# Moving half of a layer 1 step between two halves of layer 2, and filling three waits of TensorE with unread products

## The chip, the cores and the metric

The kernel runs on one core of a Trainium2 chip. Its time is the device time of one execution in microseconds (us); a kernel is given by the median of its runs. Five engines work side by side, each through its own list of instructions in order: TensorE (PE; its weight loads are PEld), VectorE (DVE), ScalarE (ACT), GpSimd (POOL) and SyncE (SP). They meet only at semaphores: an engine waits until a counter has reached a value, and what stands behind the wait in its list waits too.

## The reference, cut to what matters

A graph network and a feed-forward block, twice, on 256 nodes of 512 features and 8192 edges with 64 attributes each:

```
edge_index = stack([src, dst])
x = x + L0_gnn(layernorm(x), edge_index, w, b)      # normalised adjacency @ (x @ w) + b
x = x + L0_ffn(layernorm(x))                        # bit fields read from x and written back as one-hots
x = x + L1_gnn(layernorm(x), edge_index, edge_attr) # below
x = x + L1_ffn(layernorm(x))                        # 64 experts, the top 2 per node
```

The third line has most of the work. With z the normalised x and mish(t) = t * tanh(softplus(t)):

```
h   = mish(concat(z[src], z[dst], edge_attr) @ W1 + b1)   # layer 1, per edge
m   = mish(h @ W2 + b2)                                   # layer 2, per edge
agg = segment_sum(m, dst)                                 # sum of the messages
u   = mish(concat(z, agg) @ W3 + b3)
out = layernorm(z + u @ W4 + b4)
```

The last line takes tok, the normalised x after the graph network. It computes gates = the softmax of tok @ Wg cut to its two largest, and for every expert relu(tok @ W1e + b1e) @ W2e + b2e weighted by its gate.

## The kernel before, in words

**Precision.** Each float32 operand is held as two fp32r parts, hi and lo, and a product is the sum of three: hi·hi, hi·lo, lo·hi. ScalarE makes hi, VectorE makes lo.

**Stages.** First the adjacency matrix, x @ w0 and the convolution, with the transposes of the edge attributes (`ea_raw_part` and `ea_low_part`, groups g = 0 to 7, lines 787 and 809) put into TensorE's list wherever it has room. They leave through ScalarE as eaT. Then VectorE computes x2 and z. TensorE transposes z (line 774) and multiplies it with the two parts of W1 (line 897) into xs and xd, one row per node. SyncE stores both as tables, and GpSimd gathers from them (line 447) the rows of 512 edges at a time into `edge_rows`, with two buffers.

**The edge loop.** The edges come in 16 groups s of 512. Layer 1 of a group has two halves of 256 features. A half (`layer1(s, parity, half)`) is, for each of its two feature tiles, two products of the edge attributes with w1c (line 920) and eight transposes of the gathered rows (line 934) that add into the same PSUM bank. Groups 0 and 1 use banks of their own; group 0 takes its rows by one-hot products instead of a gather (line 927). The gather of group s waits until the two layer 1 halves of group s - 2 are done. Layer 2 of a group (`layer2(s, parity, half)`, line 953) has two halves of 256 edges, each 24 products of 128x512. Its first half writes pc, and its second half too, except that of group 0, which writes pg. `sum_half` (line 965) adds the messages of the group before into pg.

The activation mish is spread over ScalarE (exp, square, ln, exp, copy to hi) and VectorE (cap, square, the last product, lo). VectorE adds the bias of layer 2 into `pre` (`with_bias`, line 1401). A half of layer 2 waits for the lo part of layer 1 of its group, and from group 1 on for the `pre` of the half before it, since that frees the bank. The second half of group 0 waits instead until VectorE has read layer 1 of group 1 out of pg.

The order is written out by hand. On TensorE it is: layer 1 of groups 0 and 1, the first half of layer 1 of group 2, then `step(0)`, `step(1)`, ten steps in a loop, three more. A step is layer 2 first half, sum, layer 2 second half, sum, layer 1 of group s + 2. `step(0, first=True)` has no sums, and only the second half of layer 1, as the first stands ahead of it.

**After the loop.** The last group in four quarters (lines 1015, 1023), the update u (lines 1036, 1071) and u @ W4 (line 1085, out of the tiles uT and w4). VectorE takes the result from pg through two layer norms, chunk by chunk of 128 nodes, into `tok` (line 1589), with GpSimd doing the inverse roots. TensorE waits for it, transposes it into pc (line 774); ScalarE makes tokT_hi, VectorE tokT (line 1594) and tokT_lo. Then come the logits (line 1101, 16 products of 128x64), `hidden(0)` (line 1113, 24 products of 128x512), the transpose of the gates, `hidden(1)`, and the loop over eight groups of eight experts (`hidden` into pb or pa, `expert_out`, line 1137).

Of the kernel before, what the change touches and what calls it, by code (L numbers as in the profile page):

```python
# [14 lines left out]
P = 128  # L15
# [5 lines left out]
def gnn_ffn_stack(nc, x, src, dst, edge_attr, w0, b0, w1, b1, w2, b2, w3, b3, w4, b4, gamma1, beta1,  # L21
# [20 lines left out]
    with ExitStack() as ctx:  # L42
# [7 lines left out]
        def sb(name, shape, dt):  # L50
            size = 4 if dt in (F32, F32R, I32, U32) else 2
            for n in shape[1:]:
                size *= n
            t = nc.alloc_sbuf_tensor_at(name, shape, dt, offset=cursor[0])
            cursor[0] += (size + 31) // 32 * 32
            return t
# [53 lines left out]
        y0_hi = sb("y0_hi", [P, NC, D], F32R)  # L110
# [11 lines left out]
        adj = sb("adj", [P, NC, N], F32R)  # L122
# [61 lines left out]
        w4_hi = sb("w4_hi", [P, DC, D], F32R)  # L184
# [49 lines left out]
        pa, pb, pc, pg = (ctx.enter_context(nc.psum_tensor(n, [P, 2, 512], F32)) for n in ("pa", "pb", "pc", "pg"))  # L234
        l1_ps = (pb, pa)

        def l1_banks(s, half):


            return ((pa, pb), (pg, pa))[s][half] if isinstance(s, int) and s < 2 else l1_ps[half]  # L240
# [3 lines left out]
        def ea_bank(g, part):  # L244
            return (pg if g in (3, 5) else pb)[:, part, :]
# [4 lines left out]
        def l2_banks(s, half):  # L250
            return pg if isinstance(s, int) and (s, half) == (0, 1) else pc
# [520 lines left out]
        def _(pe):  # L772
            def transposed(dest, source, rows_in):
                return pe.transpose(dest, source, ident[0:rows_in, 0:rows_in])  # L774
# [10 lines left out]
            def ea_transposes(g, part, stop):  # L785
                for j in range(4):
                    last = pe.matmul(ea_bank(g, part)[:, j * P:(j + 1) * P], ea_rows(g // 2)[:, g % 2, j].rearrange("p h a -> p (h a)"),
                                     ident[:, :], start=j == 0, stop=stop and j == 3, is_transpose=True)
                return last

            def ea_raw_part(g):
                c = g // 2
                pe.wait_ge(ld_ea[c], 64)
                if g in bank_users:

                    pe.wait_ge(ea_hi_ready, 2 * bank_users[g])
                ea_transposes(g, 0, True).then_inc(eaT_ps, 1)

            def ea_low_part(g):
                if g == 0:  # L800
                    pe.wait_ge(minus_ready, 1)
                elif g in bank_users:

                    pe.wait_ge(eaT_ready, 2 * bank_users[g])
                ea_transposes(g, 1, False)
                for half in range(2):

                    pe.wait_ge(ea_hi_ready, 2 * g + half + 1)
                    last = pe.matmul(ea_bank(g, 1), minus_eye[0:EA, half, :], eaT[0:EA, bass.ts(2 * g + half, 4 * P)],
                                     start=False, stop=half == 1)  # L810
                last.then_inc(ea_lo_ps, 1)

            def count(c, parity, start, stop):
                for t in range(CT):
                    if t % (CT // 2) == 0:

                        pe.wait_ge(onehots, 2 * c + t // (CT // 2) + 1)
                    for k in range(NC):
                        last = pe.matmul(pa[:, k, 0:N], oh_s[:, parity, t, k * P:(k + 1) * P], oh_d[:, parity, t, :],
                                         start=start and t == 0, stop=stop and t == CT - 1)  # L820
                last.then_inc(counted, 1)
# [42 lines left out]
            for k in range(NC):  # L864
                pe.wait_ge(y0_lo_ready, k + 1)
                for n in range(NC):
                    for part in (y0_hi, y0_lo):
                        last = pe.matmul(pa[:, n, :], adj[:, k, n * P:(n + 1) * P], part[:, k, :],
                                         start=k == 0 and part is y0_hi, stop=k == NC - 1 and part is y0_lo)
            last.then_inc(conv_ps, 1)  # L870
            ea_low_part(2)
            for g in (4, 5, 6):
                ea_raw_part(g)
                ea_low_part(g - 1)
            ea_low_part(6)

# [7 lines left out]
            for g, dest in enumerate((pa, pg)):  # L884
# [5 lines left out]
                for n in range(NC):  # L890
# [4 lines left out]
                    for k in range(DC):  # L895
                        for a, b in ((zT_hi, w1_hi), (zT_hi, w1_lo), (zT_lo, w1_hi)):
                            last = pe.matmul(dest[:, n, :], a[:, k, at], b[:, g, k, :],  # L897
                                             start=k == 0 and a is zT_hi and b is w1_hi, stop=k == DC - 1 and a is zT_lo)
# [5 lines left out]
            def layer1(s, parity, half, first=False):  # L904
                if isinstance(s, int) and s == 1:

                    pe.wait_ge(*((xw_lo, 2 * NC), (l1["y"], 1))[half])
                elif isinstance(s, int) and s == 2:

                    pe.wait_ge(l1["y"], (2, 4)[half])  # L910
                elif not first:

                    pe.wait_ge(l1["y"], 2 * s + half - 1)
                both_parts = eaT[:, bass.ts(s, SE)]
                for j in range(2):
                    c = 2 * half + j
                    cols = slice(c * P, (c + 1) * P)
                    dest = l1_banks(s, half)[:, j, :]
                    for w in (w1c_hi, w1c_lo):
                        pe.matmul(dest, w[:, cols], both_parts, start=w is w1c_hi, stop=False)  # L920
                    if first:
                        for n, (part, which, k) in enumerate((part, which, k) for which, parts in enumerate(((xs_hi, xs_lo), (xd_hi, xd_lo)))
                                                             for k in range(NC) for part in parts):
                            if half == 0 and j == 0 and part in (xs_hi, xd_hi):

                                pe.wait_ge(xw_lo, NC * which + k + 1)
                            last = pe.matmul(dest, part[:, k, cols], ohT[:, which, k, :], start=False, stop=n == 4 * NC - 1)
                        continue
                    if half == 0 and j == 0:

                        pe.wait_ge(both_rows[parity], 16 * TPS * (s - parity) + 32 * TPS * parity)
                    for which in range(2):
                        for t in range(TPS):
                            last = pe.matmul(dest[:, t * P:(t + 1) * P], edge_rows[:, parity, which, t, cols], ident[:, :], start=False,  # L934
                                             stop=which == 1 and t == TPS - 1, is_transpose=True)
                last.then_inc(l1["psum"], 1)

            def layer2(s, parity, half, first=False):

                pe.wait_ge(l1["lo"], 2 * s + 2)  # L940
                if first and half == 1:

                    pe.wait_ge(l1["y"], 3)
                dest = l2_banks(s, half)
                for j in range(2):
                    if not first:

                        pe.wait_ge(l2["pre"], 4 * s + 2 * half + j - 1)
                    at = slice((2 * half + j) * P, (2 * half + j + 1) * P)
                    n = 0  # L950
                    for k in range(DC):
                        for a, b in ((h_hi, w2_hi), (h_hi, w2_lo), (h_lo, w2_hi)):
                            last = pe.matmul(dest[:, j, :], a[:, parity, k, at], b[:, k, :], start=n == 0, stop=n == 3 * DC - 1)  # L953
                            n += 1
                last.then_inc(l2["psum"], 1)
# [14 lines left out]
            def sum_messages(s, parity, first=False):  # L970
                for half in range(2):
                    sum_half(s, parity, half, first)


            def step(s, parity, more=True, first=False, second=False):
                layer2(s, parity, 0, first)
                if not first and not second:
                    sum_half(s - 1, 1 - parity, 0)
                layer2(s, parity, 1, first)
                if not first and not second:  # L980
                    sum_half(s - 1, 1 - parity, 1)
                if second:
                    sum_messages(s - 1, 1 - parity, first=True)
                if more:
                    if not first:
                        layer1(s + 2, parity, 0)
                    layer1(s + 2, parity, 1)
# [7 lines left out]
            layer1(0, 0, 1, True)  # L995
            layer1(1, 1, 0)
            layer1(1, 1, 1)
            layer1(2, 0, 0)

            pe.wait_ge(w_lo_ready, 2)  # L1000
            step(0, 0, first=True)
# [66 lines left out]
            for c in range(DC):  # L1068
                for k in range(DC):
                    for a, b in ((w3b_hi, aggT_hi), (w3b_lo, aggT_hi), (w3b_hi, aggT_lo)):  # L1070
                        last = pe.matmul(uT_ps(c), a[:, k, c * P:(c + 1) * P], b[:, k, :], start=False,
                                         stop=k == DC - 1 and b is aggT_lo)
# [8 lines left out]
            for k in range(DC):  # L1081
                pe.wait_ge(u_lo, k + 1)
                for n in range(NC):
                    for a, b in ((uT_hi, w4_hi), (uT_hi, w4_lo), (uT_lo, w4_hi)):
                        last = pe.matmul(pg[:, n, :], a[:, k, n * P:(n + 1) * P], b[:, k, :],
                                         start=False, stop=k == DC - 1 and a is uT_lo)
                    if k == DC - 1:
                        last.then_inc(out4_ps, 1)


            for n in range(NC):
                pe.wait_ge(tok_ready, n + 1)
                for k in range(DC):
                    last = transposed(pc[:, n, k * P:(k + 1) * P], tok[:, n, k::DC], P)
                last.then_inc(tokT_ps, 1)
# [610 lines left out]
```

## Time and profile before

| | us |
|---|---|
| median of 3 runs | 553.72 |
| lowest and highest | 553.27, 555.93 |
| the profiled execution | 558.49 |
| its span, first to last instruction | 556.7 |
| TensorE busy | 514.8 |
| VectorE, ScalarE, GpSimd busy | 444.6, 382.5, 170.7 |
| mean granted TensorE clock | 0.962 of full speed |

A time in a row is measured from the start of the span. A product of 128x512 shows 0.39 us in a row though the next one starts 0.23 us after it, because matmuls overlap; so work on TensorE is priced by the distance of starts or by the rows of the chain, which hold no overlap. The granted clock is 1.00 at 2.4 GHz and 0.50 at 1.2 GHz; a value between is a stretch in which it changed.

### The profile page before, as it was taken

To read this page: it belongs to the slowest core of one execution; us is meant where nothing else is said; L and a number is where in the kernel's file an instruction comes from. 1 tells how busy PE (TensorE), PEld (TensorE's weight loads), DVE (VectorE), ACT (ScalarE), POOL (GpSimd) and SP (SyncE) were. 2 spreads that over 40 slices of the span, in tenths; PEclk is the share of its full clock that TensorE was granted. 3 is DMA by queue.
4 is the path that set the end of the run, shared out by engine and by line. 5 is a ranking of instruction groups with operands and counts; after the bars stand their busy time and mean duration, and the time that the engine had idled before them with its cause. 6 is when DMAs were issued, how large, how long until landed. Compare 5 with 4: busy or idle time off the path is not lost.

```text
span 556.7 us, 7172 instructions
## 1 busy us (share of the span) xinstructions
PE 514.8 (92%) x2561; PEld 422.1 (76%) x2561; DVE 444.6 (80%) x706; ACT 382.5 (69%) x407; POOL 170.7 (31%) x148
## 2 busy tenths in 40 slices
PE   4988986989999999999999999999898399999995
PEld 2765765868888888888888888888776277888884
DVE  7977556389789988988988998898887868765675
ACT  1478546299789989999998999999885414333430
POOL 2023388361553563574465456100000200000001
PEclk9997897889999999999999999999999769999999
DMA  8930165331422432342342243106008835555301
GB/s 229 297 84 2 38 191 173 127 113 40 151 75 83 145 105 72 125 132 62 108 151 70 88 144 95 57 1 245 1 0 261 270 94 152 189 171 196 124 1 39
DMA packets 38703, 65.42 MB, mean 118 GB/s; under 512 B 11348, under 2 KB 19800, under 8 KB 38680
## 3 DMA queue, kind: packets, MB, share of 16 engines
q1 hardware_dynamic: 29080, 33.66, 19.5%
q0 software_dynamic: 9600, 31.46, 18.8%
q8 instruction: 13, 0.21, 0.2%
q14 instruction: 10, 0.08, 0.1%
HBM read 63.54 MB, written 1.57 MB: 117 GB/s over the span
## 4 chain that ended last, share of the span: by engine, by line
PE 76%; DVE 11%; ACT 4%; issue 4%; POOL 3%; DMA 1%; DVEq 0%; SPq 0%; POOLq 0%
PE pc L953 27%; PE pg L965 9%; PE pg L1137 8%; PE pb L934 5%; PE pb L1113 4%; PE pa L934 4%; PE pa L1113 4%; POOL edge_rows L447 3%; PE pb L920 2%; PE pa L920 2%; PE pc L774 2%; PE pa L897 1%; DVE oh_d L1216 1%; DVE oh_s L1216 1%; PE pb L1015 1%
## 5 line engine op out<-in xcount | busy, mean ns | idle before, releaser
L447 POOL DMA_INDIRECT edge_rows<-xs_rows,idx_rows x60 | 83.7, 1395 | 123.0 <-PE pa L934 98.9
L953 PE MATMUL pc<-w_hi,h_hi 128*128 128x512 f32 x232 | 92.9, 400 | 2.4 <-DVE pre L1401 2.4
L953 PE MATMUL pc<-w_hi,h_lo 128*128 128x512 f32 x232 | 91.2, 393 | 0.0
L953 PE MATMUL pc<-w_lo,h_hi 128*128 128x512 f32 x232 | 91.0, 392 | 0.0
L580 ACT ACTIVATE t<-t 128x1024 f32<-128x1024 f32 x62 | 65.6, 1058 | 14.6 <-DVE t L1361 13.6
L447 POOL DMA_INDIRECT edge_rows<-xd_rows,idx_rows x60 | 65.6, 1094 | 18.3 <-issue 18.3
L582 ACT ACTIVATE t<-t 128x1024 f32<-128x1024 f32 x62 | 65.8, 1061 | 2.0
L467 POOL TENSOR_TENSOR rstd<-var_eps,minus_half 128x1 f32<-128x1 f32 x6 | 4.9, 810 | 197.9 <-DVE var_eps L1568 197.9
L953 PEld LDWEIGHTS pc<-w_hi,h_hi 128*128 128x128 f32 x232 | 44.3, 191 | 11.4 <-issue 2.8
L1401 DVE TENSOR_TENSOR pre<-pc,b_rows 128x512 f32<-128x512 f32 x58 | 37.2, 683 | 18.7 <-PE pc L953 18.7
L953 PEld LDWEIGHTS pc<-w_hi,h_lo 128*128 128x128 f32 x232 | 44.0, 190 | 9.4
L953 PEld LDWEIGHTS pc<-w_lo,h_hi 128*128 128x128 f32 x232 | 44.2, 191 | 8.7
L1367 DVE SCALAR_TENSOR_TENSOR t<-t,pre 128x1024 f32<-128x1024 f32 x30 | 36.6, 1220 | 14.9 <-ACT t L582 14.9
L1357 DVE TENSOR_SCALAR t<-t 128x1024 f32<-128x1024 f32 x62 | 43.8, 707 | 4.7 <-ACT t L557 4.5
L965 PE MATMUL pg<-m_lo,ohd 128*128 128x512 f32 x120 | 46.7, 390 | 0.0
L965 PE MATMUL pg<-m_hi,ohd 128*128 128x512 f32 x120 | 46.7, 389 | 0.0
L569 ACT ACTIVATE t<-pre 128x1024 f32<-128x1024 f32 x30 | 31.6, 1053 | 19.0 <-DVE pre L1401 19.0
L1392 DVE TENSOR_TENSOR m_lo<-t,m_hi 128x1024 fp32r<-128x1024 f32 x30 | 36.7, 1223 | 6.5 <-ACT m_hi L596 6.5
L1361 DVE SCALAR_TENSOR_TENSOR t<-t 128x1024 f32<-128x1024 f32 x32 | 39.2, 1225 | 1.1
L1387 DVE TENSOR_TENSOR h_lo<-t,h_hi 128x1024 fp32r<-128x1024 f32 x32 | 37.7, 1217 | 1.1 <-ACT h_hi L589 1.1
L596 ACT ACTIVATE m_hi<-t 128x1024 fp32r<-128x1024 f32 x30 | 31.8, 1061 | 6.9 <-DVE t L1367 6.1
L751 ACT ACTIVATE gT_hi<-pc 128x1024 fp32r<-128x1024 f32 x7 | 7.2, 1024 | 42.1 <-PE pc L774 42.1
(332 smaller groups left out, 1201.3 us busy)
## 6 DMA issues: line engine op xcount, KB each, us to landing
fw_raw<-in_L_ffn_W_dram SPq DMA_DIRECT2D x16, 1024.0 KB, 7.7
w_sb<-in_L_gnn_W_dram SPq DMA_DIRECT2D x2, 2048.0 KB, 10.5
fb_rows<-in_L_ffn_b_dram SPq DMA_DIRECT2D x8, 256.0 KB, 5.9
ea_raw<-in_edge_attr_dram SPq DMA_DIRECT2D x8, 128.0 KB, 5.0
w_sb<-in_L_gnn_weight_dram SPq DMA_DIRECT2D x1, 1024.0 KB, 7.8
w_raw<-in_L_gnn_W_dram SPq DMA_DIRECT2D x1, 1024.0 KB, 7.9
w_sb<-in_L_gnn_W_dram SPq DMA_DIRECT2D x1, 1024.0 KB, 11.4
edge_rows<-xs_rows,idx_rows POOLq DMA_INDIRECT x60, 3.9
```

The costliest lines, as they stand in the source:

```text
L447: pool.indirect_dma_start(edge_rows[:, s % 2, which, t, :], None, (xs_rows, xd_rows)[which][:, :], bass.IndirectOffsetOnAxis(idx_rows[:, w ...
L580: act.activation(t[:, half], t[:, half], ACT.Ln, bias=1.0 if square_here else 2.0).then_inc(layer["ln"], 1)
L582: act.activation(t[:, half], t[:, half], ACT.Exp, scale=-1.0).then_inc(layer["r"], 1)
L934: last = pe.matmul(dest[:, t * P:(t + 1) * P], edge_rows[:, parity, which, t, cols], ident[:, :], start=False, stop=which == 1 and t == TP ...
L953: last = pe.matmul(dest[:, j, :], a[:, parity, k, at], b[:, k, :], start=n == 0, stop=n == 3 * DC - 1)
L965: last = pe.matmul(pg[:, n, :], ohd[:, parity, 2 * half + j, n * P:(n + 1) * P], part[:, half, j, :], start=first and half == 0 and j == 0 ...
L1113: last = pe.matmul(dest[:, n, :], a[:, k, at], b[:, parity, :, k, :], start=k == 0 and a is tokT_hi and b is fw1_hi, stop=k == DC - 1 and ...
L1137: last = pe.matmul(pg[:, n, :], a[:, k, at], b[:, parity, k, :], start=False, stop=final and k == HC // P - 1 and a is lo)
L1357: dve.tensor_scalar(t[:, half], t[:, half], EXP_CAP, None, ALU.min).then_inc(layer["cap"], 1)
L1361: dve.scalar_tensor_tensor(out=t[:, half], in0=t[:, half], scalar=2.0, in1=t[:, half], op0=ALU.add, op1=ALU.mult).then_inc(layer["square"], 1)
L1387: dve.tensor_tensor(h_lo[:, parity, 2 * half:2 * half + 2, :], t1[:, half], h_hi[:, parity, 2 * half:2 * half + 2, :].bitcast(F32), ALU.su ...
L1401: dve.tensor_tensor(pre2[:, half, j, :], source[:, j, :], b2_rows[:, :], ALU.add).then_inc(l2["pre"], 1)
```

## The change

A helper `keep_clock(count, stationary, moving)` makes `count` products of 128x512 into bank 0 of pc. Nobody reads them, no semaphore is raised by them and none is waited for; what is put into pc behind them starts its sums anew. It is called in two places before z (9 products behind the raw transposes of group 5, 3 behind those of group 6) and once behind u @ W4 (36 products) ahead of the wait for tok. Besides, `layer1(2, 0, 0)` moves from ahead of `step(0)` to between the halves of layer 2 in it. Only TensorE's list changes.

```diff
+            def keep_clock(count, stationary, moving):
+
+                for _ in range(count):
+                    pe.matmul(pc[:, 0, :], stationary, moving, start=True, stop=True)
...
             for g in (4, 5, 6):
                 ea_raw_part(g)
+                if g >= 5:
+                    keep_clock((9, 3)[g - 5], adj[:, 0, 0:P], y0_hi[:, 0, :])
                 ea_low_part(g - 1)
             ea_low_part(6)
...
             def step(s, parity, more=True, first=False, second=False):
                 layer2(s, parity, 0, first)
+                if first:
+                    layer1(s + 2, parity, 0)
                 if not first and not second:
                     sum_half(s - 1, 1 - parity, 0)
                 layer2(s, parity, 1, first)
...
             layer1(1, 1, 0)
             layer1(1, 1, 1)
-            layer1(2, 0, 0)
 
             pe.wait_ge(w_lo_ready, 2)
             step(0, 0, first=True)
...
+            keep_clock(36, w4_hi[:, 0, 0:P], w4_hi[:, 1, :])
             for n in range(NC):
                 pe.wait_ge(tok_ready, n + 1)
```

## Rows read from the trace of the kernel before

**Rows 1.** The page: busy us of the engines; the chain that ended last, by engine.

```profile
PE 514.8 (92%) x2561; PEld 422.1 (76%) x2561; DVE 444.6 (80%) x706; ACT 382.5 (69%) x407; POOL 170.7 (31%) x148
...
PE 76%; DVE 11%; ACT 4%; issue 4%; POOL 3%; DMA 1%; DVEq 0%; SPq 0%; POOLq 0%
```

**Rows 2.** TensorE's waits: waiting line, what ended it, us in total, times, longest.

```profile
PE pc L774 <- DVE tok L1589: 8.7, 1, 8.7
PE pb L934 <- DMA edge_rows<-xd_rows,idx_rows: 4.3, 1, 4.3
...
PE pc L953 <- DVE pre L1401: 2.4, 1, 2.4
...
PE pg L809 <- ACT eaT L482: 2.0, 1, 2.0
PE pb L1015 <- DVE h_lo L1387: 1.5, 1, 1.5
```

**Rows 3.** TensorE in order of time, 90 to 123: start, us, engine, line, [idle before].

```profile
90.51 0.48 PE L920 MATMUL pb<-eaT,w1c_hi 128*128 128x512 f32 x1
...
95.50 1.97 PE L934 MATMUL pb<-ident,edge_rows 128*128 128x128 f32 x8 [4.28 <-DMA edge_rows<-xd_rows,idx_rows]
...
99.68 0.78 PE L953 MATMUL pc<-w_hi,h_hi 128*128 128x512 f32 x1
...
122.07 0.76 PE L953 MATMUL pc<-w_hi,h_hi 128*128 128x512 f32 x1 [2.36 <-DVE pre L1401]
```

**Rows 4.** VectorE in order of time, 89 to 122.

```profile
89.31 1.23 DVE L1387 TENSOR_TENSOR h_lo<-t,h_hi 128x1024 fp32r<-128x1024 f32 x1 [1.12 <-ACT h_hi L589]
...
106.16 1.29 DVE L1401 TENSOR_TENSOR pre<-pc,b_rows 128x512 f32<-128x512 f32 x2 [10.33 <-PE pc L953]
...
112.50 1.28 DVE L1401 TENSOR_TENSOR pre<-pg,b_rows 128x512 f32<-128x512 f32 x2
...
121.24 1.28 DVE L1401 TENSOR_TENSOR pre<-pc,b_rows 128x512 f32<-128x512 f32 x2
```

**Rows 5.** The chain, 100 to 182: start, us, what it went through.

```profile
122.07 7.11 PE pc L953 x24
...
133.26 0.87 PE pb L934 x8
...
138.15 5.46 PE pc L953 x24
```

**Rows 6.** Stretches: PE, PEld, DVE, ACT, POOL busy us (instructions), PEclk, DMA share, GB/s.

```profile
50.00:57.00 7.00, 5.94 (x19) 4.05 (x20) 4.41 (x17) 6.62 (x12) 2.48 (x2) 0.50 0.00 0
...
84.00:88.00 4.00, 4.00 (x19) 3.70 (x20) 2.92 (x3) 2.12 (x2) 3.09 (x4) 0.57 0.69 199
392.00:396.00 4.00, 3.38 (x15) 2.81 (x16) 3.94 (x8) 2.42 (x4) 0.00 (x0) 1.00 0.00 0
...
444.00:451.00 7.00, 5.67 (x25) 5.05 (x26) 5.66 (x9) 1.19 (x2) 0.78 (x1) 0.50 0.01 5
...
158.01:177.88 19.87, 19.87 (x106) 16.85 (x105) 17.78 (x23) 18.05 (x19) 9.72 (x8) 1.00 0.36 107
```

**Rows 7.** The chain of the whole span, at the first products with W1.

```profile
57.56 4.21 PE pa L897 x12
```

**Rows 8.** TensorE in order of time, 435 to 451.

```profile
435.77 0.39 PE L1085 MATMUL pg<-w_hi,uT_lo 128*128 128x512 f32 x1
444.81 2.11 PE L774 MATMUL pc<-ident,tok 128*128 128x128 f32 x8 [8.65 <-DVE tok L1589]
447.44 3.65 PE L1101 MATMUL pa<-wg_sb,tokT 128*128 128x64 f32 x16 [0.52 <-DVE tokT L1594]
```

**Rows 9.** The chain, 370 to 557, at the first hidden layer.

```profile
451.09 7.97 PE pb L1113 x24
```

**Rows 10.** VectorE in order of time, 446 to 456.

```profile
446.61 0.69 DVE L1594 COPY tokT<-pc 128x512 f32<-128x512 f32 x1 [0.87 <-ACT tokT_hi L736]
...
455.66 0.29 DVE L1626 TENSOR_TENSOR gates<-probs,chosen 128x128 f32<-128x128 f32 x1
```

## What the change should do to the time, written before it ran

> **What bounds the kernel now.** I read the page first: TensorE is busy 92% of the span, and the chain of work that ended last runs through it for 76% [rows 1]. So TensorE's work and its gaps set the time, and the next view is the list of what TensorE waited for. Its largest waits stand exactly where the diff edits: 8.7 us for tok, 4.3 us for the gathered rows of layer 1's third group of edges, 2.4 us for DVE's pre, 2.0 us for an evacuation by ScalarE (eaT) before z is ready [rows 2]. Third, the order of TensorE's and VectorE's work around the 4.3 us wait [rows 3, 4], and the chain of the same stretch for warm prices [rows 5]. Fourth, a table of stretches with the granted clock [rows 6]: 1.00 is 2.4 GHz, 0.50 is 1.2 GHz. In a loop step the line 158.01 to 177.88 shows TensorE busy 19.87 of 19.87 us, ScalarE 18.05 and VectorE 17.78. Nothing but TensorE bounds the loop, though the other two are close behind, and what is won ahead of it should go through. Last, the two stretches of the keep_clock calls [rows 7 to 10].
>
> Below, a product is one 128x512 fp32r matmul. 24 of them take 5.46 us at full clock [rows 5], 0.2275 us each.
>
> **Edit 1, layer 1's half of group 2 between layer 2's halves of group 0.** Nothing is added or removed: 4 products with w1c and 16 transposes move behind 24 products. Before: TensorE issues the first w1c product of that half at 90.51, waits 4.28 us until the rows have landed, goes on at 95.50, and only at 99.68 starts layer 2 [rows 3]. After: layer 2's first half needs h_lo of group 0, which VectorE finishes at 89.31 + 1.23 = 90.54 [rows 4], just as TensorE comes free. It runs from 90.6 to 90.6 + 5.46 = 96.1. I price it warm because the clock rises within 84 to 88 (mean 0.57, [rows 6]) and TensorE has no gap between there and 90.5.
>
> The rows landed at about 95.5 [rows 3], so the moved half now finds them. Its price is two products and 8 transposes twice, 2 x (2 x 0.2275 + 0.87) = 2.65 us [rows 5], to 98.7. Layer 2's second half ends at 98.7 + 5.46 = 104.2.
>
> What is late next is VectorE's chain. It added the first pre at 106.16, after 10.33 us of idleness [rows 4], and can now do it at 96.1, 10.05 earlier. Its in-order work up to the second pre (112.50) would then be ready at 102.45, but that pre reads the product that ends at 104.2. So TensorE decides, and the shift is 112.50 - 104.2 = 8.3 us. From there VectorE and ScalarE need 121.24 - 112.50 = 8.74 us to the next pre, unchanged: 112.9. TensorE meanwhile does the other half of layer 1 and 24 products, to 104.2 + 2.65 + 5.46 = 112.3, so it is ready when that pre comes. Layer 2's second half of group 1 started at 122.07, 0.83 us behind that pre [rows 3, 4], and will start at about 113.75.
>
> TensorE's gap there shrinks from 2.36 us to about 1.4 us. After the 2.36 us gap the 24 products took 7.11 us, not 5.46 [rows 5]: the low clock cost 1.65 us. A shorter gap has a witness: ahead of L1015, at 392.6, TensorE waited 1.5 us [rows 2], and the stretch 392 to 396 shows 1.00 [rows 6]. I take the clock as kept: 8.3 + 1.65 = 9.95 us. The other end is 8.3 us.
>
> Queues: the gathers of group 3 wait for the fourth layer 1 half, which does not move. Those of group 4 wait for the sixth, which comes at 106.9 instead of about 114.8. TensorE needs either only a whole step later, so the gather queue hides both. The added order also makes layer 2's second half wait behind the gathered rows: if they landed later than 96.1 the excess would be paid in full, and today the margin is 0.6 us.
>
> **Edit 2, 9 and 3 unread products before z.** They fill TensorE's wait for eaT, 2.05 us of idleness [rows 2]: 9 x 0.2275 = 2.05 us and 3 x 0.2275 = 0.68 us. The work behind them (transposes for ScalarE) is read later than it is made, as ScalarE has other copies queued; so they cost nothing. Without that cover they cost at most 2.7 us. What they can bring: the stretch 50 to 57 was at 0.50 [rows 6], and the first 12 products of z and W1 took 4.21 us [rows 7] instead of 12 x 0.2275 = 2.73, so 1.5 us if the clock stays high into them. The transposes of z themselves lie beside ScalarE's copies and bring nothing.
>
> Does the clock stay? Between the last unread product (about 51) and 57.48 TensorE has only 16 transposes, four short products and gaps of 0.5 to 1 us. In the same stretch of before, it is busy 5.94 of 7.00 us with that work and the clock does not rise [rows 6]. I take the nearest row: nothing gained. Bounds: 1.5 us gained, 0.5 us lost (the clock falling later and so rising a little later).
>
> The Trainium skill (TensorE: Matmul & The Clock Gate, Part 4: PE-mode transpose) says that transposes do not count as TensorE being busy for the clock. By that rule edit 2 brings nothing; without it, 1.5 us. The stretch 50 to 57 agrees with the rule. The stretch 84 to 88, mostly transposes (16 with a few products), has a mean clock of 0.57 [rows 6], so the clock rose within it: that speaks against the rule.
>
> **Edit 3, 36 unread products before tok.** TensorE's last product of the stage starts at 435.77 [rows 8], so it is free at 436.0. 36 x 0.2275 = 8.2 us: until 444.2, inside the 8.65 us gap, and tok is ready at 444.8. They cost nothing by 0.6 us; at the low clock they would take 15.4 us and delay tok's transposes by 6.6 us, but the clock is still high at 436.
>
> Now 444 to 451 is at 0.50 [rows 6]. Warm, it goes so. The four transposes of tok's first half take 0.5 us instead of 1.05 (8 took 2.11 cold [rows 8], 8 others 0.87 warm [rows 5]), so VectorE's tokT moves from 446.61 to 446.05 [rows 10], and with it its whole queue up to the gates, from 455.66 + 0.29 = 455.95 to 455.4. TensorE's 16 logits products took 3.65 us cold [rows 8]. At half price they take 1.8, but the second eight wait for VectorE's second tokT, so they end near 448.9. The 24 products of the first hidden layer follow: 448.9 + 5.46 = 454.4, where before they ended at 451.09 + 7.97 = 459.06 [rows 9]. Next comes the transpose of the gates, which needs 455.4. So the gates are late next, and the gain is 458.95 - 455.4 = 3.55 us. With the gates out of the way it would be 4.6, so 1.0 us of it turns into a wait. Behind that, VectorE's first sum in g_sb starts 3.7 us earlier too, so the loop over the experts, which TensorE fills, moves as a whole.
>
> Bounds: 0.5 us, if the clock falls while TensorE does only transposes and small products (the 24 then cost 7.97 again), and 3.7 us. I take 3.55, since nothing in that stretch is a gap of over 0.6 us.
>
> **Sum.** 9.95 + 0 + 3.55 = 13.5 us. The profiled execution took 558.49 us (span 556.7, 1.8 around it) and would take 545.0. It is 4.8 us above the median of the runs, 553.72. Nothing in the terms scales with that difference, so the forecast is 553.72 - 13.5 = 540.2.
>
> **Rivals.**
> - *Clock held before z.* Edit 2 brings its 1.5 us as well: 538.7. For it: 12 more products and no gap above 1.1 us before 57.5. Against: the stretch of before that stayed at 0.50 while busy.
> - *Low clock after the 1.4 us gap.* Edit 1 is worth 8.3: 541.9. For it: the gap of 2.05 us ahead of the work on eaT, before 50, was enough to bring the clock down. Against: the 1.5 us gap was not.
> - *The unread products do not do what they are for.* The clock falls between 444.8 and 449, where TensorE does only transposes and 64-column products, and the 24 products run cold: edit 3 is worth 0.5, edit 2 nothing: 540.2 + 3.05 = 543.3. The skill's rule on transposes would have it so. For it: 444 to 451, busy 5.67 of 7 us, did not raise the clock [rows 6]. Against: in a loop step 32 transposes stand among the products and the clock stays at 1.00.
> - *Slower.* The loop turns to the VectorE and ScalarE ring. TensorE enters the loop about 1.6 us earlier relative to pre than today; if VectorE does not catch up, every step waits. ScalarE has 19.87 - 18.05 = 1.8 us of room in a step, and it decides from the point where the ring is longer than 19.87 us. Over the 12 steps it must add more than 13.5 + 2.8 = 16.3 us, 1.36 us a step, to come out slower: say 557. A gap of 2 us in each step would, as the low clock adds 1.65. Against: TensorE has no wait in a loop step today (busy 19.87 of 19.87, [rows 6]), and TensorE is today the longer of the two by 1.8 us.
> - *Most of edit 1 given back* (the rows land late because layer 2's operands are now read beside the gathers, or a wait I took as covered is not): 545 to 551.
>
> **How the numbers follow.** Forecast 42%; clock held before z 17%; low clock after the gap 15%; unread products without use 13%; given back 7%; no difference 3%; slower 3%. The range 537.5 to 545.3 holds the first four, about 85%; what it leaves out is the given-back case and the two last. The measurement tells about 0.5% (2.8 us) from no change. Faster by more: all but the last two and a sliver of the given-back case, 0.93; within 0.5% 0.04; slower 0.03.
>
> **What would show it.** TensorE: no gap between 88 and 106; the second half of layer 2 (pg) starting at 98.7, layer 2's second half of group 1 at about 113.8 behind a gap of 1.4 us and at full clock; the loop step still 19.87 us. Clock 0.50 at 57 to 60 (if 1.00, edit 2 works). Unread products from 428 to 436 in the new time, then clock 1.00 through the logits and the first hidden layer, and a wait of 1 us for the gates. I am wrong if the loop step lengthens, if TensorE waits for edge_rows behind layer 2, or if the clock falls around the logits.

## The result, and the profile after

| | before, us | changed, us |
|---|---|---|
| median of 6 runs | 553.74 | 544.62 |
| lowest and highest | 553.27, 555.93 | 544.35, 545.05 |
| the profiled execution | 558.49 | 544.70 |
| its span | 556.7 | 542.8 |
| mean granted clock in it | 0.962 | 0.996 |

The ratio is 0.9832 (95% interval 0.9815 to 0.9848): the change makes the kernel 1.7% faster, 9.1 us by the medians. The prediction said 540.2 (537.5 to 545.3), 13.5 us less. The time lies in its range, but at its slow end: none of the cases that the range was made of came out above 543.3, and the gain is a third smaller than forecast. The two profiled executions do differ by 13.8 us, nearly the forecast sum. So the sum may be right for that pair and wrong for the medians.

The waits of TensorE in the changed kernel, from the view that [rows 2] is from (us in total, times, longest):

```profile
PE pg L941 <- DMA edge_rows<-xd_rows,idx_rows: 2.9, 1, 2.9
...
PE pc L960 <- DVE pre L1410: 1.5, 1, 1.5
PE pc L960 <- DVE h_lo L1396: 1.3, 1, 1.3
PE pa L904 <- DVE zT_lo L1339: 1.2, 1, 1.2
...
PE pc L774 <- DVE gates L1635: 0.8, 1, 0.8
...
PE pc L774 <- DVE tok L1598: 0.7, 2, 0.5
```

The 8.7 us for tok have shrunk to 0.7, since unread products fill them. The 4.3 us for the rows of group 2 are gone. The wait for pre is 1.5 us instead of 2.4. Three waits are new: 1.3 us for h_lo, as TensorE now comes to layer 2 of group 0 before VectorE is done, 0.8 us for the gates, forecast as 1.0, and 1.2 us for zT_lo, ahead of the first products with W1. The last is what the unread products before z earned in the transposes of z: TensorE is through with them sooner, and the first product with W1 still starts at 57.46, as it did at 57.48 before.

TensorE in order of time around the moved half, for [rows 3]:

```profile
89.36 0.47 PE L960 MATMUL pc<-w_hi,h_hi 128*128 128x512 f32 x1 [1.31 <-DVE h_lo L1396]
...
94.89 0.39 PE L927 MATMUL pb<-eaT,w1c_hi 128*128 128x512 f32 x1
...
95.35 1.03 PE L941 MATMUL pb<-ident,edge_rows 128*128 128x128 f32 x8
...
97.48 0.48 PE L960 MATMUL pg<-w_hi,h_hi 128*128 128x512 f32 x1
...
112.79 0.47 PE L960 MATMUL pc<-w_hi,h_hi 128*128 128x512 f32 x1 [1.47 <-DVE pre L1410]
```

VectorE in order of time, for [rows 4]:

```profile
87.99 1.23 DVE L1396 TENSOR_TENSOR h_lo<-t,h_hi 128x1024 fp32r<-128x1024 f32 x1 [1.13 <-ACT h_hi L589]
...
95.09 1.29 DVE L1410 TENSOR_TENSOR pre<-pc,b_rows 128x512 f32<-128x512 f32 x2 [0.56 <-PE pc L960]
...
103.23 1.29 DVE L1410 TENSOR_TENSOR pre<-pg,b_rows 128x512 f32<-128x512 f32 x2 [1.51 <-PE pg L960]
...
111.97 1.28 DVE L1410 TENSOR_TENSOR pre<-pc,b_rows 128x512 f32<-128x512 f32 x2
```

The order is the one the prediction drew: layer 2, the moved half with no wait, layer 2, then VectorE's chain of 111.97 - 103.23 = 8.74 us to the next pre, the same to a hundredth as in [rows 4], and a gap of 1.47 us. Every time is 0.9 to 1.3 us earlier than drawn. The first products with W1 ran at full clock in this execution, and the chain of the changed kernel has 3.00 us for what took 4.21 in [rows 7]:

```profile
57.46 3.00 PE pa L904 x12
```

The lo part of layer 1 of group 0 is then ready at 87.99 + 1.23 = 89.22 instead of 90.54.

Stretches of the changed kernel, for [rows 6] (PE, PEld, DVE, ACT, POOL busy us, PEclk, DMA share, GB/s):

```profile
50.00:57.00 7.00, 4.98 (x28) 3.10 (x26) 4.39 (x17) 6.76 (x13) 2.52 (x2) 1.00 0.00 0
57.00:60.00 3.00, 2.54 (x11) 2.13 (x12) 3.00 (x4) 2.24 (x5) 2.76 (x1) 1.00 0.00 0
...
436.00:440.00 4.00, 3.54 (x23) 3.18 (x24) 4.00 (x5) 0.54 (x1) 0.00 (x0) 1.00 0.02 4
440.00:446.00 6.00, 5.19 (x25) 3.99 (x24) 4.81 (x22) 2.50 (x5) 0.00 (x0) 1.00 0.66 196
```

And TensorE around tok, for [rows 8]:

```profile
425.39 8.32 PE L816 MATMUL pc<-w_hi 128*128 128x512 f32 x36
434.18 0.75 PE L774 MATMUL pc<-ident,tok 128*128 128x128 f32 x4 [0.46 <-DVE tok L1598]
...
436.43 2.21 PE L1110 MATMUL pa<-wg_sb,tokT 128*128 128x64 f32 x16 [0.52 <-DVE tokT L1603]
...
444.99 0.41 PE L774 MATMUL pc<-ident,gates 128*64 128x128 f32 x2 [0.81 <-DVE gates L1635]
```

The 36 products take 8.32 us and end 0.46 us ahead of tok. The logits take 2.2 us instead of 3.65, and TensorE is ready for the gates 0.81 us early.

**Where all of the difference lies.** Four marks cut an execution: A, the end of layer 2 of group 1, where the sums of group 0 begin; the first transpose of tok; the first product of the third hidden layer; the end of the span. Between A and tok, the edge loop and the update, the traces have 315.63 us before (444.81 - 129.18) and 315.66 after (434.18 - 118.52). From the third hidden layer to the end they have 89.25 in both (556.7 - 467.45, 542.8 - 453.55). The marks, before and changed:

```profile
129.18 3.63 PE pg L965 x16
467.45 0.48 PE L1113 MATMUL pb<-fw_hi,tokT_hi 128*128 128x512 f32 x1
...
118.52 3.63 PE pg L972 x16
453.55 0.48 PE L1122 MATMUL pb<-fw_hi,tokT_hi 128*128 128x512 f32 x1
```

So the rival in which the loop turns to VectorE and ScalarE is out, and two numbers per execution say it all: A, and B, from the first transpose of tok to the third hidden layer.

### The profile page after: what moved, and what is told of

The parts are those of the page before. It is cut to its first block, busy times and chain, and to the rows that moved or that the text cites. A ratio compares the mean times of both kernels' runs of the same rounds, so it can differ in the third digit from the quotient of the medians.

```text
span 542.8 us, 7268 instructions
## 1 busy us (share of the span) xinstructions
PE 511.9 (94%) x2609; PEld 419.6 (77%) x2609; DVE 444.8 (82%) x706; ACT 382.2 (70%) x407; POOL 173.9 (32%) x148
## 4 chain that ended last, share of the span: by engine, by line
PE 78%; DVE 12%; ACT 7%; issue 2%; DMA 0%; POOL 0%; DVEq 0%; SPq 0%
PE pc L960 27%; PE pg L972 9%; PE pg L1146 8%; PE pb L941 5%; PE pa L941 4%; PE pa L1122 4%; PE pb L1122 3%; PE pb L927 2%; PE pa L927 2%; PE pa L824 2%; PE pc L774 1%; PE pa L904 1%; DVE t L1376 1%; PE pb L1023 1%; PE pg L960 1%
## 5 line engine op out<-in xcount | busy, mean ns | idle before, releaser
L447 POOL DMA_INDIRECT edge_rows<-xs_rows,idx_rows x60 | 86.3, 1439 | 109.1 <-PE pa L941 86.4
L960 PE MATMUL pc<-w_hi,h_hi 128*128 128x512 f32 x232 | 91.8, 396 | 2.8 <-DVE pre L1410 1.5
L580 ACT ACTIVATE t<-t 128x1024 f32<-128x1024 f32 x62 | 65.6, 1058 | 13.8 <-DVE t L1370 12.8
```

The source lines that it names most:

```text
L447: pool.indirect_dma_start(edge_rows[:, s % 2, which, t, :], None, (xs_rows, xd_rows)[which][:, :], bass.IndirectOffsetOnAxis(idx_rows[:, w ...
L580: act.activation(t[:, half], t[:, half], ACT.Ln, bias=1.0 if square_here else 2.0).then_inc(layer["ln"], 1)
```

## Experiments

All were timed beside the kernel before, in three sets of runs on three chips: the first four below, the next four, the last two. A difference across sets is called so.

**The kernel before once more.** No edit.

> The kernel before, unchanged, with a second profile and more timed runs with the clock of each. The result left two sizes apart: the profiled executions differ by 558.49 - 544.70 = 13.8 us, the medians by 9.1. Theory A (the first profiled execution of before was an unlucky one: TensorE's clock was low for longer in it, mean 0.962, than in the runs that make the median): the timed runs of before stand near 553.7 with a mean clock clearly above 0.962, 0.97 to 0.985, and the second profile shows some of the stretches 57 to 60, 95 to 101, 122 to 125, 444 to 456 at 1.00. Theory B (profiling itself costs 4.8 us, whatever the clock): the second profiled execution takes 558 again at the clock of the timed runs.

Measured: 555.38 (12 runs, 553.53 to 556.40) beside 555.16 (23 runs, 553.23 to 558.64). Theory A holds in what it says of the first profiled execution, though the times are 1.5 us above the 553.7 and the clocks mostly below the 0.97 to 0.985 that it named. Of its four stretches, only the one at 122 is at 1.00 throughout in the second profile. The mean clock of these 35 runs goes from 0.962 to 0.973, and only one stands at 0.962, where the first profiled execution was: the slowest, 558.64. A line through the 35 gives 3.4 us per 0.01 of mean clock (correlation -0.74). The second profiled execution took 555.68 at 0.970, like the unprofiled ones at that clock, so profiling does not cost 4.8 us and theory B is out. Its chain, 100 to 130 and at the first hidden layer:

```profile
121.60 5.72 PE pc L953 x24
...
445.60 3.65 PE pa L1101 x16
449.25 6.91 PE pb L1113 x24
```

The first line is after a gap of 2.4 us, the same gap after which [rows 5] has 7.11 us for these 24 products. Here they ran at full clock. The last has 6.91 us for what took 7.97 in [rows 9]: the clock was back 3 us behind the first of these products here (452 to 453 shows 0.98) and 5 us behind it there (456 to 457 shows 0.91). The same program, the same gaps, and another share of low clock.

**Each edit alone.**

```diff
+                if first:
+                    layer1(s + 2, parity, 0)
...
-            layer1(2, 0, 0)
```

> Edit 1 alone. Theory A (the order is worth its wait, 8 us, in every execution, and the clock's share is a draw): 553.7 - 8 to 9 = 545 to 546. Rival (the three edits are worth what the two traces show of each, scaled to the medians: 9.3 of 13.8): 553.7 - 6.1 = 547.6.

Measured: 546.69 (5 runs, 546.45 to 547.67) beside 555.16, ratio 0.985 (0.9833 to 0.9868): 8.5 us. The order alone carries nearly all of the gain: theory A's 8 to 9 us and not the rival's 6.1.

```diff
+                if g >= 5:
+                    keep_clock((9, 3)[g - 5], adj[:, 0, 0:P], y0_hi[:, 0, :])
```

> Edit 2 alone (12 unread products before z). By the traces 1.3 us (the first products of z and W1 take 3.0 us instead of 4.2). Theory A: in the runs that make the median the clock falls there too, so 552.4. Rival: before's timed runs keep the clock there anyway, so within 0.3 us of 553.7. Third, if the products only move the fall to a later point: 553.7 or slightly above.

Measured: 554.54 (12 runs, 553.15 to 557.40) beside 555.16, ratio 0.9996 (0.9976 to 1.0016): nothing that can be told. The 1.3 us of theory A lie just at the edge of the interval; the two others are not told apart.

```diff
+            keep_clock(36, w4_hi[:, 0, 0:P], w4_hi[:, 1, :])
```

> Edit 3 alone (36 unread products before tok). By the traces 3.3 us: 550.4. The gap ahead is 8.65 us in every execution, so the clock falls in every one, but how soon it rises again may differ. Theory A: 1 to 3.5 us by execution, so 550.4 to 552.7. Rival: the whole of 3.3 in the median, and then order and z products are worth 5.8 together.

Measured: 552.51 (6 runs, 551.72 to 554.02) beside 555.16, ratio 0.9956 (0.9939 to 0.9973): 2.65 us by the medians. That is inside theory A's 1 to 3.5, and the rival's 3.3 lies at the edge of the interval. Beside the order (546.69 against 544.84, below, across sets) it is 1.85. Its waits and the end of the longest are telling too:

```profile
PE pb L939 <- DMA edge_rows<-xd_rows,idx_rows: 6.4, 1, 6.4
...
PE pc L958 <- DVE pre L1407: 2.4, 1, 2.4
...
94.23 1.97 PE L939 MATMUL pb<-ident,edge_rows 128*128 128x128 f32 x8 [6.36 <-DMA edge_rows<-xd_rows,idx_rows]
```

In this execution the clock was at 1.00 from 80 to 88, and what TensorE saved by it came out as a longer wait for the rows of group 2: 6.4 us, not 4.3. GpSimd issues one gather after the other from 70 to 102, 0.30 us apart and without a wait for TensorE, and the rows land when it gets there. So a faster TensorE in layer 1 of group 1 is worth nothing ahead of that wait in the old order. The rows landed at 94.23 instead of 95.50 because the gathers began earlier: the first products with W1 took 2.94 us and not 4.21.

**The change again.** No edit against the changed kernel.

> The changed kernel once more, beside the others on one chip. Alone the order gave 8.5 us, the 36 products before tok 2.65, the 12 before z 0.6 (unclear). If they add up: 555.2 - 11.7 = 543.5. If the first measurement (9.1 less) holds: about 546 on this chip or 544.6 where before is at 553.7, and then the parts overlap by 2 us or more.

Measured: 544.99 (5 runs, 544.76 to 545.22) beside 553.89 (17 runs): ratio 0.983 (0.9798 to 0.9862). So the first measurement stands, and adding each part's difference from its own median of before (11.7 us) was wrong by 2.6 to 2.8 us. Before's median moved between 553.7 and 555.2 from one set of runs to the next, so differences from it can't be added. The edited kernels have 546.69 (order), 544.84 (order and tok) and 544.99 (all), but the first is from the set in which before stood 1.3 us higher, so how much of its distance to the others is the 36 products is open.

**Order and tok, without the 12 products before z.**

> Edits 1 and 3 without the 12 products before z. Theory A (before z the clock falls in nearly every execution of this variant, and what is won there goes through once TensorE no longer waits for the rows of group 2): 1 to 1.5 us slower than the changed kernel. Rival (the 12 products bring nothing in company either, as alone): the same within 0.4 us.

Measured: 544.84 (5 runs, 544.38 to 546.88), against 544.99 for all three on the same chip. The rival holds: no difference. Two stretches of this kernel, and the second of them in the first profile of before:

```profile
50.00:57.00 7.00, 5.89 (x19) 4.02 (x20) 4.38 (x17) 6.66 (x12) 2.55 (x2) 0.57 0.00 0
57.00:60.00 3.00, 3.00 (x13) 2.27 (x12) 2.99 (x4) 2.55 (x5) 2.71 (x1) 0.86 0.00 0
...
57.00:60.00 3.00, 3.00 (x9) 2.22 (x8) 2.97 (x4) 2.61 (x5) 2.76 (x1) 0.50 0.00 0
```

Without the 12 products the clock does fall before z, 0.57, but from 57 to 60, where the products with W1 are, it is back at 0.86. The changed kernel's second profile has 0.83 and 0.84 in these two stretches. What the first profile of before shows, 0.50 through both ([rows 6] and the last line), is the worst of the cases seen.

**The wait kept, its low clock taken away.** In the kernel before:

```diff
+                    if isinstance(s, int) and s == 2 and half == 0 and j == 0:
+                        keep_clock(18, w2_hi[:, 0, 0:P], w2_hi[:, 1, :])
                     if half == 0 and j == 0:
```

> The kernel before, order unchanged, with 18 unread products ahead of the wait for the rows of group 2: they fill its 4.3 to 4.6 us gap (18 x 0.2275 = 4.1 us). The wait stays, only the low clock behind it goes. It splits edit 1's 8.5 us into wait and clock. Theory A: behind the gap 16 transposes, 2 products with w1c and the first products of layer 2 ran low from 95.5 to 101.1, half of 5.6 us: 2.8 us, less what TensorE then waits for VectorE: 552.3 to 552.9 if before is at 555.2. Rival (the clock has little part in edit 1): 555 within 0.5.

Measured: 552.96 (12 runs, 552.16 to 553.81) beside 553.89, ratio 0.9971 (0.9954 to 0.9988): 1.6 us by the ratio, 0.9 by the medians. The clock behind the wait has a part in edit 1, though less of it arrives in the medians than the 2.3 to 2.9 expected. The rest, some 6 us of edit 1's 7 to 8, is the wait itself and the 24 products that now lie in it. On the spot the size was right: from the landing of the rows to the second half of layer 2 this trace has 102.00 - 94.27 = 7.73 us, and the four other traces with the old order have 9.60 to 10.46. Its chain shows where part of the gain went:

```profile
96.70 5.48 PE pc L960 x24
...
118.10 7.34 PE pc L960 x24
125.44 3.63 PE pg L972 x16
```

The first 24 products are at full clock, as meant. In this execution the gap of 2.4 us further on did bring the clock down, as in the first profile of before, and cost 7.34 - 5.7 = 1.6 us.

**The gates later.** In the changed kernel:

```diff
-            pe.wait_ge(gates_ready, 1)
-            for n in range(NC):
-                last = transposed(pc[0:EX, 0, n * P:(n + 1) * P], gates[:, n, :], P)
-            last.then_inc(gatesT_ps, 1)
             pe.wait_ge(neg_max, 1)
             hidden(1, 1)
+            pe.wait_ge(gates_ready, 1)
+            for n in range(NC):
+                last = transposed(pg[0:EX, 0, n * P:(n + 1) * P], gates[:, n, :], P)
+            last.then_inc(gatesT_ps, 1)
+            gated_transposes(0, True)
             pe.wait_ge(gatesT_ready, 1)
```

> The changed kernel, in which the gates are transposed behind the second hidden layer instead of ahead of it (into pg), the first gated transposes stand ahead of the products with b2, and VectorE adds beta2 to x3 one step later. In the trace of the changed kernel the chain goes from tok through VectorE to the gates (444.95) and TensorE waits 0.8 us for them. If the gates bound this stretch as the prediction had it, TensorE goes straight from the first to the second hidden layer, and 1.0 to 1.5 us goes: about 543.3 where the changed kernel is at 544.6. Rival (behind it fw1_lo of the third group is late instead, as VectorE's queue has not become shorter): 0 to 0.5 us.

Measured: 545.62 (5 runs, 543.32 to 546.85), 0.6 us slower than the changed kernel in the same set, so in the median neither the 1.0 to 1.5 us nor the rival's 0 to 0.5 came. The runs fall into two groups: 543.32 and 543.57 at a clock of 0.993, and 545.62 to 546.85 at 0.985 to 0.991. The first group is the expected gain. The profiled execution (545.81) is of the second, and shows a cost. Two stretches of its profile:

```profile
436.00:440.00 4.00, 3.45 (x21) 3.07 (x21) 3.81 (x5) 0.76 (x2) 0.00 (x0) 0.83 0.00 0
440.00:446.00 6.00, 6.00 (x24) 4.88 (x23) 4.39 (x20) 0.77 (x4) 0.00 (x0) 0.83 0.64 149
```

The 36 products hold the clock to tok, and then it can fall in the 4 us in which TensorE has only transposes and 64-column products. The prediction's third rival is real, but it did not decide. The chain here has 6.67 us for the first hidden layer instead of 5.46, and the logits take 2.65 instead of 2.21; in the changed kernel's own order up to 0.8 us of such a loss could have vanished in the wait for the gates, which no run shows. The Trainium skill (TensorE: Matmul & The Clock Gate, Part 4: PE-mode transpose) says that full clock does not engage for transposes, as they do not count as busy in the same way. This stretch fits that (0.83). But the changed kernel has the same transposes and small products behind tok, and its clock stayed at 1.00 in both its traces, and so it did from 80 to 88, with 32 transposes among 8 products. So the traces do not bear the rule out as it stands, and they don't show what decides.

**Real products in place of the small ones.** In the kernel with the gates later, eight products of the first hidden layer go ahead of the logits and sixteen behind them. `hidden_part(n, pairs, first, last)` is `hidden(0, 0)` for one half of the nodes and some of the pairs of parts:

```diff
+            pe.wait_ge(fw1_lo_ready, 1)
+            pe.wait_ge(tokT_hi_ready, 1)
+            hidden_part(0, ((tokT_hi, fw1_hi), (tokT_hi, fw1_lo)), True, False)
...
+            hidden_part(1, ((tokT_hi, fw1_hi), (tokT_hi, fw1_lo)), True, False)
             pe.wait_ge(tokT_lo_ready, NC)
-            hidden(0, 0)
+            for n in range(NC):
+                last = hidden_part(n, ((tokT_lo, fw1_hi),), False, True)
+            last.then_inc(f1_ps, 1)
```

> The kernel with the gates transposed later, and besides the first eight products of the first hidden layer (nodes 0 to 127, hi parts of tok) put ahead of the logits, where TensorE waited 0.5 us for tokT and then had 2.2 us of small products. In the kernel with the gates later alone the runs fell apart: 543.3 and 543.6 at a clock of 0.993, 545.6 to 546.9 at 0.985 to 0.991, and its trace shows the clock low from the logits on (0.86, 0.83). Theory A (the clock falls there in some executions because 4 us hold only transposes and small products; real products put there hold it): median 542.5 to 543, all runs within 0.7 us. Rival (the fall is a matter of the gap ahead of tok and comes as often as before): the same two groups of runs, 542.5 and 545.5.

Measured: 543.09 (5 runs, 542.67 to 543.46) beside 554.18, ratio 0.9792 (0.9776 to 0.9809). The two groups are gone, the mean clock is 0.992 to 0.995 in every run, and the kernel is 1.5 to 1.9 us faster than the changed one (544.62 and 544.99, across sets; beside the kernel before of its own set each has 0.9792, 0.9832 and 0.983). Theory A holds, with a median 0.1 above its figure and a spread of 0.8 instead of 0.7. The 1.5 to 1.9 us are those of both edits together, the gates later and the real products ahead of the logits: against the better group of the gates later alone (543.3 and 543.6) the real products bring 0.2 to 0.5, and what they take away is the slower group. Behind the gates VectorE bounds this kernel. Its chain there:

```profile
445.05 0.30 DVE gates L1650
...
445.38 1.29 DVE g_sb L1661 x2
446.67 1.20 DVE g_sb L1666 x2
447.87 2.20 DVE fw_lo L1525
450.07 2.21 DVE fw_lo L1521
452.28 0.04 issue
452.32 5.74 PE pb L1133 x24
```

**A fill for the wait for the rows of group 1.**

```diff
             layer1(0, 0, 1, True)
+            keep_clock(11, w2_hi[:, 0, 0:P], w2_hi[:, 1, :])
```

> The same, and 11 unread products ahead of layer 1 of group 1, where TensorE waits 2.8 us for the first gathered rows in every trace (11 x 0.2275 = 2.5 us). In some executions the clock falls in that gap (0.62 at 84 to 88 in the kernel with the gates later), in others not. Theory A: where it fells it costs up to 1 us, most of which the wait for h_lo behind it hides: 0 to 0.4 us less than without, and less spread. Rival: the wait for h_lo (1.3 to 1.5 us, there in every trace) hides all of it: no difference.

Measured: 543.04 (5 runs, 542.71 to 543.36) against 543.09: no difference. The wait for h_lo behind it is 1.4 us in its trace. That this wait hides what the clock costs is shown by two traces without the fill, the changed kernel and then the kernel with the gates later:

```profile
84.00:88.00 4.00, 4.00 (x31) 3.41 (x29) 1.79 (x3) 2.68 (x4) 3.08 (x4) 1.00 0.71 198
...
84.00:88.00 4.00, 4.00 (x21) 3.51 (x20) 1.80 (x3) 2.68 (x4) 3.09 (x4) 0.62 0.71 205
```

At 1.00 TensorE waits 1.31 us for h_lo and starts layer 2 at 89.36; at 0.62 it does not wait and starts at 89.41. These last two kernels are the fastest run here.

## Why the prediction was right or wrong

The two numbers of each trace, A and B as above, in us:

| trace | A | B | execution |
|---|---|---|---|
| before, first | 129.2 | 22.6 | 558.49 |
| before, second | 127.3 | 21.6 | 555.68 |
| only before z | 126.1 | 21.5 | 554.23 |
| only before tok | 125.7 | 19.4 | 551.72 |
| rows' wait filled | 125.4 | 21.5 | 553.63 |
| only order | 118.4 | 21.6 | 546.69 |
| order and tok | 118.8 | 19.4 | 544.84 |
| changed, first | 118.5 | 19.4 | 544.70 |
| changed, second | 118.9 | 19.4 | 544.99 |

**The step that failed.** "Nothing in the terms scales with that difference": the profiled execution was 4.8 us above the median, and the sum made on it was taken off the median unchanged. But the terms were full of low clock, and low clock is what set that execution apart. Its A is 129.2 where the other traces with the old order have 125.4 to 127.3, and its B is 22.6 where the others without the 36 products have 21.5 or 21.6. With A = 125.7 and B = 21.6 an execution of before takes 558.49 - 3.5 - 1.0 = 554.0, and with A = 127.3 it takes 555.6; the medians of its four sets of runs are 553.74, 553.89, 554.18 and 555.16. The 125.7 is from no trace of before: it is that of the kernel with the 36 products alone, whose order up to A is the same, and it is taken because it fits three of the four medians. Against it the change is worth 125.7 - 118.5 = 7.2 and 21.6 - 19.4 = 2.2, together 9.4 us, and 9.1 was measured; with the 127.3 of before's own second trace it would be 11.0. In the profiled pair it was 10.7 and 3.2, and the forecast was 9.95 and 3.55. The mechanisms of edits 1 and 3 were read well, but on one draw of the clock. That 544.62 is still in the range is owed to the width of the range and not to the sum, as none of the rivals that widened it decided the time. The Trainium skill (TensorE: Matmul & The Clock Gate, Part 1: The HAM clock gate) says that the point at which the clock rises varies from run to run of one kernel. The traces agree: the first hidden layer took 7.97 and 6.91 us in two executions of the same program. Had I weighed that, the terms at low clock would have been ranges and not values.

**Edit 1.** Right in its order: no wait for the rows, TensorE ahead of the second pre, VectorE's 8.74 us, a gap of 1.4 us (1.47) and the clock kept behind it. Mis-sized in its last term: 1.65 us for low clock after the 2.36 us gap is there in two of the five traces with the old order (24 products in 7.11 and 7.34), and absent in three (5.72, 5.69, 5.72). Where it is there it is 1.4 to 1.6, as 24 products behind a gap take 5.7 us at full clock and not 5.46. The 8.3 hold more low clock than in other executions too: from the landing of the rows to the second half of layer 2 the first profile has 10.46 us and the three others without a fill have 10.21, 9.98 and 9.60, and the rows landed at 95.50 and there at 95.28, 94.30 and 94.23. The edit measured 8.5 us alone, and 7.2 by the A of 125.7. The wait for h_lo was drawn as none and is 1.3 us where the clock was high before; it costs nothing, as TensorE came that much earlier.

**Edit 2.** The forecast of nothing was right in the result and only partly in its reason. I said the clock would not hold through z. It does in two of the six traces with the 12 products, at 1.00 from 50 to 60 in the first profile of the changed kernel, and falls in four (0.80 to 0.87 from 50 to 57). It still brings nothing in the median, because without the 12 products it is mostly back in time for the products with W1: 0.86 to 0.97 from 57 to 60 in four of the six traces without them, 0.50 and 0.58 in the two of before. With them that stretch has 0.73 to 0.89 where the clock fell. The sign "if 1.00, edit 2 works" came, and the edit does not: the first rival came true in its mechanism in some executions, and its 1.5 us existed only against the first profile.

**Edit 3.** Right in its mechanism: the 36 products take 8.3 us (8.2), cost nothing, and the gates are late next by 0.8 us (1.0). The gain was forecast as 3.55 and is 3.3 between the first profiles and 2.2 between the others; in medians it is 2.65 alone and 1.85 across sets. The term that was mis-sized is the 7.97 us of the first hidden layer, which is 6.8 to 6.9 in the four other traces without the 36 products.

**Slips that did not touch the result.** The four waits called the largest are not the four largest: TensorE also waited 4.2 us for idx_f, 3.6 for oh_d and 2.7 for the rows of group 1, and the diff leaves these alone. The 458.95 in the sum of edit 3 stands in no row; the 459.06 named just ahead of it gives 3.66 instead of 3.55. And unread products from 428 to 436 do not follow from a shift of 9.95 us, by which they start at 426.05; they start at 425.39.

**The rivals.** The slower one and the given-back one are out: the loop has the same length. The unread products without use is out as well, for tok: B is 19.4 in four traces of four. The clock can fall behind tok, as the kernel with the gates later showed, but in these four it did not.

## What to carry to other kernels

A sum made on one profiled execution must be compared with the medians before it is trusted: where the profiled one is slower, and its mean clock lower than that of the timed runs, the terms at low clock are too large, and a second profile shows by how much. An in-order engine that waits for a transfer with ready work behind it gains by reordering, and here this gain was there in every run; filling its gaps with unread products is worth what the clock costs on the path that ends last, which is nothing as far as another wait stands right behind. And small products and transposes can be given real large ones as company: together with a later transpose of the gates that gained 1.5 to 1.9 us more, and the slow group of runs that the later gates alone had was gone.

## What was not expected of the hardware

The same gap, 2.4 us ahead of layer 2 of group 1, brought the clock down in two executions and left it at 1.00 in three. A mean clock of 0.962 to 0.973 for one program went with 5.4 us of its time. What sets the draw was not tried.
